# The first chunk of a three-layer cross network brought in and used in two halves

**Profile.** The page is one execution under the profiler, slowest core; times in us unless marked ns, Lnnn a source line. Parts: engine busy times, 40 slices in busy tenths (PEclk is TensorE's granted clock), DMA queues, the critical chain, the costliest instruction groups (busy, mean ns, idle before and its releaser), DMA issues.

```text
span 511.1 us, 5457 instructions
## 1 busy us (share of the span) xinstructions
PE 482.7 (94%) x1632; PEld 304.8 (60%) x1632; DVE 439.0 (86%) x407; ACT 274.5 (54%) x315; POOL 393.4 (77%) x260
## 2 busy tenths in 40 slices
PE   0598899999999999999999999999999999999997
PEld 0135556666575656566665756565666657566656
DVE  0366998999999999999999999999999999996650
ACT  2043756474747566564747485665647474854431
POOL 6886688897988888888989888888889895573430
PEclk9999999999999999999999999999999999999997
DMA  6578717354271818072543618180725436110000
GB/s 225 159 276 331 306 61 269 111 187 189 67 310 29 348 28 344 10 282 94 193 183 99 276 47 329 28 341 18 279 94 198 180 122 252 62 53 0 1 1 0
DMA packets 24243, 81.56 MB, mean 160 GB/s; under 512 B 4961, under 2 KB 16865, under 8 KB 20130
## 3 DMA queue, kind: packets, MB, share of 16 engines
q1 hardware_dynamic: 19762, 80.01, 41.0%
q0 software_dynamic: 4096, 1.06, 2.1%
q10 hardware_dynamic: 368, 0.30, 0.2%
HBM read 76.62 MB, written 4.72 MB: 159 GB/s over the span
## 4 chain that ended last, share of the span: by engine, by line
PE 86%; POOL 4%; DVE 3%; DMA 2%; issue 2%; ACT 2%; ACTq 0%; DVEq 0%
PE y L745 16%; PE side L717 10%; PE side L745 9%; PE side L755 8%; PE side L757 8%; PE side L756 7%; PE y L755 7%; PE y L757 7%; PE y L756 7%; POOL emb L406 3%; PE side L721 3%; PE side L818 2%; POOL low_S L416 1%; DVE rough L500 1%; DMA x_still<-scratch 1%
## 5 line engine op out<-in xcount | busy, mean ns | idle before, releaser
L416 POOL TENSOR_TENSOR low_S<-rough,high_S 128x1024 fp32r<-128x1024 f32 x112 | 265.8, 2399 | 61.5 <-ACT high_S L624 61.2
L406 POOL DMA_INDIRECT emb<-in_tables,rows_sb x128 | 124.6, 973 | 36.7 <-issue 34.4
L624 ACT ACTIVATE high_S<-rough 128x1024 fp32r<-128x1024 f32 x112 | 118.4, 1058 | 53.6 <-DVE rough L500 52.7
L508 DVE TENSOR_TENSOR low_D<-rough_d,high_D 128x1024 fp32r<-128x1024 f32 x64 | 78.3, 1223 | 24.2 <-ACT high_D L624 23.7
L745 PE MATMUL y<-prod,wp_sb 128*128 128x512 f32 x200 | 94.0, 592 | 0.5 <-DVE prod L500 0.5
L500 DVE TENSOR_TENSOR rough<-x_rot,side 128x1024 f32<-128x1024 f32 x64 | 77.6, 1213 | 8.6 <-ACT side L593 8.6
L624 ACT ACTIVATE high_D<-rough_d 128x1024 fp32r<-128x1024 f32 x64 | 65.7, 1027 | 30.3 <-PE side L757 18.5
L593 ACT ACTIVATE kept<-side,cb_sb 64x512 f32<-64x512 f32 x31 | 21.2, 683 | 84.2 <-PE side L757 83.7
L755 PE MATMUL side<-high_S,w_high 128*128 128x512 f32 x120 | 58.9, 490 | 1.9 <-POOL low_S L416 1.8
L717 PE MATMUL side<-prod,w_sb 128*128 128x512 f32 x128 | 57.7, 593 | 2.9 <-DVE prod L480 2.9
L745 PEld LDWEIGHTS y<-prod,wp_sb 128*128 128x128 f32 x200 | 37.7, 189 | 35.6 <-issue 33.0
(11 more groups left out here) (68 smaller groups left out, 651.7 us busy)
## 6 DMA issues: line engine op xcount, KB each, us to landing
x_rot<-scratch SPq DMA_DIRECT2D x15, 2560.0 KB, 12.0
x_rot<-scratch SPq DMA_DIRECT2D x15, 1536.0 KB, 6.2
x_still<-scratch SPq DMA_DIRECT2D x61, 64.0 KB, 1.8
scratch<-emb SPq DMA_DIRECT2D x16, 192.0 KB, 2.0
emb<-in_tables,rows_sb POOLq DMA_INDIRECT x128, 2.3
x_rot<-scratch SPq DMA_DIRECT2D x1, 2048.0 KB, 8.8
x_rot<-scratch SPq DMA_DIRECT2D x2, 768.0 KB, 5.4
x_rot<-in_w_split SPq DMA_DIRECT2D x1, 1408.0 KB, 8.7
```

Source lines behind the costliest of these rows:

```text
L406: nc.gpsimd.indirect_dma_start(out=emb[:, k, j, :], out_offset=None, in_=tables, in_offset=bass.IndirectOffsetOnAxis(ap=rows_sb[:, k, j:j ...
L416: nc.gpsimd.tensor_tensor(low["S"][:, at, :, :], rough[:, slot("rough S", k, layer, g), :, :], high["S"][:, at, :, :].bitcast(F32), ALU.su ...
L508: nc.vector.tensor_tensor(low["D"][:, at, :, :], rough_d[:, :, :], high["D"][:, at, :, :].bitcast(F32), ALU.subtract).then_inc(s_low["D"][ ...
L624: nc.scalar.activation(high[kind][:, slot(f"parts {kind}", k, layer, g), :, :], src, ACT.Copy).then_inc(s_high[layer], 1)
```

**Starting point.**

| | before |
|---|---|
| median of three runs | 513.59 us |
| profiled execution, its own time | 512.9 us |
| its span | 511.1 us |
| TensorE busy | 482.7 us (94%) |
| VectorE busy | 439.0 us (86%) |
| GpSimd busy | 393.4 us (77%) |
| ScalarE busy | 274.5 us (54%) |
| TensorE busy in 34 to 50, 50 to 64, 64 to 100, 100 to 470 us | 13.57, 11.56, 34.90, 370.0 us |
| DMA busy share in 25 to 34 and in 34 to 50 us | 0.94, 0.72 |

**Task.**

```python
def cin(x0, Ws, bs):                      # x0: 512 x 32 fields x 16
    h, xs = x0, []
    for i, W in enumerate(Ws):            # three layers of 128 outputs
        z = (x0[:, :, None, :] * h[:, None, :, :]).reshape(B, F * G, E)   # G rows of h
        y = relu(einsum('oc,bce->boe', W, z) + bs[i][None, :, None])
        x_keep, h = (y[:, :64], y[:, 64:]) if i != 2 else (y, y)
        xs.append(x_keep)
    return sum(concatenate(xs, axis=1), axis=2)

e = stack([tbl_f[ids[:, f]] for f in range(32)], axis=1)
z = cin(e, [W0, W1, W2], [b0, b1, b2])                   # 512 x 256
h = relu(concatenate([z, dense_ctx], 1) @ W_top1 + b_top1)
h = relu(h @ W_top2 + b_top2)
y = h @ W_top3                                           # 512 x 1
```

**Change tried.** Chunk 0 is looked up in two halves of four transfers each, and each half is stored, loaded (five tiles of `x_rot` and `x_still`, 256 columns) and used by layer 0 by itself. In scratch, a half's rows are half as long. The remaining eleven tiles of chunk 0 are asked for, each in two halves, once both halves of the first five have come. The split weights are loaded in two parts: that of layer 1 at the start (six groups of eleven), that of layer 2 (five groups) behind the first load of chunk 1, and it is rounded and split in step 0. Of chunk 2, four look-ups instead of five stand ahead of step 0. TensorE's warming matmuls change from 4 and 4 to 4, 3 and 3.

```diff
+CH, JH = C // 2, JC // 2
...
+        split_at = len([g for l, g in SPLIT if l == 0]) * GT * O
+        W_COLS = [slice(0, split_at), slice(split_at, len(SPLIT) * GT * O)]
...
+        def rounds(i, k):
+            return i + (k != 0)
         def loads(i, k):
-            return 16 * (i + 1)
...
+        def half_rows(hf, row):
+            v = scratch[0, 0:1, :]
+            return v.tensor, v.offset + (hf * ROWS + row) * CH
+        def store_half(eng, hf, at):
+            part, first, times = PIECES[at]
+            n = part.stop - part.start
+            tensor, at_row = half_rows(hf, HALF * first)
+            rows = emb[:, 0, hf * JH:(hf + 1) * JH, :].rearrange("p (a j) e -> p a (j e)", a=1)
+            eng.dma_start(bass.AP(tensor, at_row, [[CH // Q, n], [HALF * 3 * CH, times], [1, CH // Q]]),
+                          rows[part, :, :].to_broadcast([n, times, JH * E])).then_inc(s_halfStore[hf], 16)
+        def load_half_still(eng, hf, quarters):
+            for q in quarters:
+                tensor, at_row = half_rows(hf, STILL[q])
+                eng.dma_start(x_still[F * q:F * q + F, 0, hf * CH:(hf + 1) * CH],
+                              bass.AP(tensor, at_row, [[CH, F], [1, CH]])).then_inc(s_halfStill[hf], 16)
+        def load_half(eng, hf, t0, t1, done):
+            tensor, at_row = half_rows(hf, t0)
+            eng.dma_start(x_rot[:, 0, t0:t1, hf * CH:(hf + 1) * CH],
+                          bass.AP(tensor, at_row, [[CH, P], [CH, t1 - t0], [1, CH]])).then_inc(done, 16)
...
-            sp.dma_start(w_stage, w_split).then_inc(s_stage, 16)
+            sp.dma_start(w_stage[:, W_COLS[0]], w_split[:, W_COLS[0]]).then_inc(s_stage, 16)
...
-            sp.wait_ge(s_gather[0], 16 * JC)
-            store_piece(sp, 0, 0, 0)
-            sp.wait_ge(s_store, stored(0))
-            load(0, 0, 0, GT, s_start[0])
-            load_still(sp, 0, 0, [Q - 1])
-            load(0, 0, GT, T0 + 1, s_start[1])
-            sp.wait_ge(s_start[0], 16)
-            sp.wait_ge(s_still[0], 16 * Q)
-            load(0, 0, T0 + 1, PART_0, s_x[0][0])
-            load(0, 0, PART_0, T, s_x[0][1])
+            for hf in range(2):
+                sp.wait_ge(s_half[hf], 16 * JH)
+                store_half(sp, hf, 0)
+                sp.wait_ge(s_halfStore[hf], 16 * STORES)
+                load_half(sp, hf, 0, GT, s_start[hf][0])
+                load_half_still(sp, hf, [Q - 1])
+                load_half(sp, hf, GT, T0 + 1, s_start[hf][1])
+            for done in s_start[1]:
+                sp.wait_ge(done, 16)
+            sp.wait_ge(s_halfStill[1], 16 * Q)
+            for hf in range(2):
+                load_half(sp, hf, T0 + 1, PART_0, s_rest[0])
+            for hf in range(2):
+                load_half(sp, hf, PART_0, T, s_rest[1])
             store(1, 0, 1)
             sp.wait_ge(s_store, stored(1))
             load_still(sp, 1, 1)
             load(1, 1, 0, PART, s_x[1][0])
+            sp.dma_start(w_stage[:, W_COLS[1]], w_split[:, W_COLS[1]]).then_inc(s_stage, 16)
             load(1, 1, PART, T, s_x[1][1])
             store(2, 0, 2)
@@ -368,7 +420,7 @@
             load_still(sp, 2, 2)
             load(2, 2, 0, PART, s_x[2][0])
-            sp.wait_ge(s_wlow, 1)
+            sp.wait_ge(s_wlow, 2)
             load(2, 2, PART, T, s_x[2][1])
...
-            FIRST_2 = 5
+            FIRST_2 = 4
...
-                look_up(c, range(JC if c < 2 else FIRST_2))
+                if c == 0:
+                    look_up(0, range(JH), s_half[0])
+                    look_up(0, range(JH, JC), s_half[1])
+                else:
+                    look_up(c, range(JC if c < 2 else FIRST_2))
...
+            def split_weights(layer):
+                cols = W_COLS[layer]
+                dve.wait_ge(s_whigh, layer + 1)
+                nc.vector.tensor_tensor(w_low[:, :, :, :].rearrange("p k t o -> p (k t o)")[:, cols], w_stage[:, cols],
+                                        w_high[:, :, :, :].rearrange("p k t o -> p (k t o)")[:, cols].bitcast(F32),
+                                        ALU.subtract).then_inc(s_wlow, 1)
...
+            def layer0_half(hf):
+                cols, done = slice(hf * CH, (hf + 1) * CH), [s_madeHalf, s_made0][hf]
+                still = x_still[:, 0, cols]
+                dve.wait_ge(s_halfStill[hf], 16 * Q)
+                for g in range(NG0 - 1):
+                    dve.wait_ge(s_start[hf][g], 16)
+                    nc.vector.tensor_tensor(prod[:, slot("P", -1, -1, g), :, cols], x_rot[:, 0, GT * g:GT * g + GT, cols],
+                                            still.rearrange("p (a n) -> p a n", a=1).to_broadcast([P, GT, CH]),
+                                            ALU.mult).then_inc(done, 1)
+                dve.wait_ge(done, NG0 - 1)
+                nc.vector.tensor_tensor(still, x_rot[:, 0, T0, cols], still, ALU.mult).then_inc(done, 1)
...
+                        if edge == 0 and g in ((T0 + 1) // GT, PART_0 // GT):
+                            dve.wait_ge(s_rest[g // (PART_0 // GT)], 32)
+                        if g == PART // GT and edge != 0:
+                            dve.wait_ge(s_x[k][1], loads(i, k))
...
                 if edge == 0:
+                    split_weights(1)
...
-            layer0(0, 0, 0, -1)
+            layer0_half(0)
+            layer0_half(1)
+            split_weights(0)
...
+            def round_weights(layer):
+                cols = W_COLS[layer]
+                act.wait_ge(s_stage, 16 * (layer + 1))
+                nc.scalar.activation(w_high[:, :, :, :].rearrange("p k t o -> p (k t o)")[:, cols], w_stage[:, cols],
+                                     ACT.Copy).then_inc(s_whigh, 1)
+            for hf in range(2):
+                act.wait_ge(s_half[hf], 16 * JH)
+                for at in range(1, STORES):
+                    store_half(act, hf, at)
+                act.wait_ge(s_halfStore[hf], 16 * STORES)
+                load_half_still(act, hf, range(Q - 1))
+                if hf == 0:
+                    round_weights(0)
...
                 if edge == 0:
+                    round_weights(1)
                     layer0(1, False)
...
+            def layer0_half(hf):
+                cols, done = slice(hf * CH, (hf + 1) * CH), [s_madeHalf, s_made0][hf]
+                for g in range(NG0):
+                    pe.wait_ge(done, g + 1)
+                    for t in range(GT if g < NG0 - 1 else 1):
+                        moving = prod[:, slot("P", -1, -1, g), t, cols] if g < NG0 - 1 else x_still[:, 0, cols]
+                        mm = nc.tensor.matmul(y[0][:, cols], w0_sb[:, GT * g + t, :], moving,
+                                              start=g == 0 and t == 0, stop=g == NG0 - 1)
+                    if hf:
+                        mm.then_inc(s_used[-1], 1)
...
 
+                    pe.wait_ge(s_wlow, 2)
                     pe.wait_ge(s_kept[1], 1)
...
-            WARM_BEFORE, WARM_BETWEEN = 4, 4
+            WARM_BEFORE, WARM_HALF, WARM_BETWEEN = 4, 3, 3
...
-            pe.wait_ge(s_store, stored(0))
+            pe.wait_ge(s_halfStore[0], 16 * STORES)
             keep_warm(WARM_BEFORE, y[1])
-            layer0(0, 0, True)
+            layer0_half(0)
+            keep_warm(WARM_HALF, y[1])
+            layer0_half(1)
             keep_warm(WARM_BETWEEN, y[1])
             pe.wait_ge(s_wlow, 1)
```

More of the change, by code:

```diff
@@ L225, in dlrm_tower @@
         s_still = [sem(f"s_still{a}") for a in range(SLOTS)]
-        s_start = [sem("s_start0"), sem("s_start1")]
+        s_half = [sem("s_half0"), sem("s_half1")]
+        s_halfStore = [sem("s_halfStore0"), s_store]
+        s_halfStill = [sem("s_halfStill0"), sem("s_halfStill1")]
+        s_start = [[sem(f"s_start{hf}{g}") for g in range(2)] for hf in range(2)]
+        s_rest = [sem("s_rest0"), sem("s_rest1")]
+        s_madeHalf = sem("s_madeHalf")
         s_x = [[sem(f"s_x{a}{b}") for b in range(2)] for a in range(SLOTS)]
@@ L278, in dlrm_tower @@
         HAND = [slice(G, P), slice(0, G)]
+        def rounds(i, k):
+            return i + (k != 0)
         def loads(i, k):
-            return 16 * (i + 1)
+            return 16 * rounds(i, k)
         def stored(c):
@@ L302, in load_still @@
                               scratch[c, STILL[q]:STILL[q] + F, :]).then_inc(s_still[k], 16)
+        PIECES = ((slice(0, P), 0, 3), (slice(0, G), 5, 2), (slice(G, P), 2, 1))
         def store_piece(eng, c, k, at):
-            part, first, times = ((slice(0, P), 0, 3), (slice(0, G), 5, 2), (slice(G, P), 2, 1))[at]
+            part, first, times = PIECES[at]
             n = part.stop - part.start
@@ L317, in _ @@
             sp.dma_start(cb_sb[:, :], cin_bias).then_inc(s_cb, 16)
-            sp.dma_start(w_stage, w_split).then_inc(s_stage, 16)
+            sp.dma_start(w_stage[:, W_COLS[0]], w_split[:, W_COLS[0]]).then_inc(s_stage, 16)
             sp.dma_start(wp_sb[:, :, :, :], w_plain).then_inc(s_wp, 16)
             def store(c, i, k):
```

(42 more changed lines are left out.)

**Effect.** The edit cost 1.2% of the run time.

The changed kernel is slower: 519.33 us median of six runs (518.86 to 520.59) against 513.18 us (511.40 to 515.25), ratio 1.0121 with a 95% interval of 1.0096 to 1.0147. The profiled execution is the slowest of the six, 520.59 us; its span is 518.8 us against 511.1 us. VectorE is as busy as before (440.0 against 439.0 us) and TensorE 3.3 us busier (486.0 against 482.7 us), so of the 7.7 us by which the span grew more than half is waiting.

The account below looks back on a forecast made before the run. The prediction took TensorE to bound the kernel from about 77 us on. Against 513.59 us its terms netted between 1 us later and 2 us earlier: no change, 513.1 us, range 510.3 to 515.3.

Parts of the forecast that it names:

- The second half is there 2 us earlier: At chunk 0's start: the second half, bringing half the bytes, arrives 2 us earlier, allowing 1 us for ScalarE's rounding.
- Layer 1 of chunk 0 begins 4 us earlier: After chunk 0's layer 0: layer 1 could begin about 4 us earlier, near 27.5 us instead of 31.55 us.
- The transfers behind chunk 0's start set the pace: Behind chunk 0's start: following transfers set the pace, so most of the roughly 4 us gain is not kept.
- The rest of chunk 0 ends 1 us earlier, and chunk 1's first load moves by as much: Chunk 0's remaining tiles, in 1 KB pieces, start about 2 us and end 1 us earlier; chunk 1's load comes 1 us earlier.
- the strongest way to a slower kernel: Slow 1 KB pieces end chunk 0's rest 2 us later, pushing loads behind it by 3 us more: about 516.5 us.
- 640 KB ahead of the second load cost 1.9 us, and the delay at ScalarE's copy is 0.9 us: Weights ahead of chunk 1's second load cost about 1.9 us; it ends some 0.9 us later, delaying chunk 2's store and copy.
- The look-up moved behind layer 1's low parts gives some back: Chunk 2's fifth look-up, moved later, lets GpSimd begin 1.25 us earlier, giving back some of the delay.

Follow-up runs that it names:

- three partial repairs together: Changed kernel with all split weights loaded at the start, tiles 8 to 15 of chunk 0 in 8 KB runs, both halves stored before loading: 517.06 us.

**Why the prediction was wrong.**

The forecast was no change, 513.1 us, within 510.3 to 515.3 us; it became 519.33 us. What it had right is where to look: the path runs through chunk 1's loads, the store of chunk 2 and ScalarE's copy of chunk 2's still block, which came 7.64 us late. The sizes on that path were wrong, one of them in sign.

The main cause is that chunk 1's loads, and chunk 2 behind them, arrive later, so that TensorE's steady part starts later. About half of it comes from the halves: with the weights loaded at the start and five look-ups, so that only the halves are left of the change, the kernel took 516.79 us, ratio 1.0051 (1.0024 to 1.0077); chunk 1's first load came 4.04 us late and the copy of chunk 2 4.15 us. The whole change has 1.0121 (1.0096 to 1.0147); the rest comes with the load of the 640 KB of layer 2's split weights between chunk 1's two loads and with the look-up that was moved, together. The place of that load has a price of its own: alone on the kernel before it took 516.50 us, ratio 1.0056 (1.0034 to 1.0077); with that load moved to the start and all else kept it was 512.67 us, ratio 0.9989 (0.9967 to 1.0011). In the changed kernel, with only that load put back to the start, 518.31 us are left, no clear gain: the look-ups of chunk 2 then land last.

- **The second half is there 2 us earlier.** This step failed, in sign, and it is the first that did. The rest of chunk 0, which waits for the second half, was asked for at 26.40 instead of 24.23 us. The queues were issuing the first half's loads until 16.05 us, so the second half's store went out at 16.07 instead of 14.58 us, ScalarE's last part of it at 16.84 us; it was then in flight beside the first half's loads until 21.09 us. With both stores ahead of all loads the rest was asked for 0.96 us earlier and chunk 1's first load came 2.08 us earlier; when the long runs and the early weights were added to that, the load came at 40.95 us again, so how much of the delay is due to this order is not settled.
- **Layer 1 of chunk 0 begins 4 us earlier.** It began 1.36 us earlier (30.19 against 31.55 us), and VectorE then stood for 3.97 us until 38.78 us, since the other tiles were not there.
- **The transfers behind chunk 0's start set the pace.** Before the change they only just kept up. There the chain of waits holds no transfer from 24.25 to 56.11 us; around chunk 1's first product it reads (start, us, what):

```profile
41.91 1.01 DVE low_D L508
43.06 1.22 DVE prod L480
44.41 3.67 PE side L717 x8
```

That product takes the first load of chunk 1, which landed at about 42.9 us (issued at 36.65 us, 6.2 us to landing), by estimate 0.2 us ahead. So compute and transfers ran level: layer 1 started earlier and gained nothing, and transfers that came later cost their whole delay.

- **The rest of chunk 0 ends 1 us earlier, and chunk 1's first load moves by as much.** The rest ended at 38.76 us and not at about 33.4 us (issued at about 24.6 us, 8.8 us to landing), and that load came 4.84 us later. With the halves alone it is 4.04 us, so nearly all of it is theirs. The prediction had named a late end of the rest as the strongest way to a slower kernel, and it came, but not for the reason given: with 2,048 of the 2,816 KB in runs of 8 KB instead of 1 KB the load came 0.88 us earlier and the kernel took 519.85 us. Another part is a trailing end: in 36.8 to 39.7 us the DMA share is 0.10, while SyncE waits for the store of chunk 1. What makes it trail was not tried.
- **640 KB ahead of the second load cost 1.9 us, and the delay at ScalarE's copy is 0.9 us.** The term itself was about right: chunk 1's second load landed 14.9 us after its issue with the 640 KB in the way and 12.4 us with the weights at the start; alone on the kernel before it was 13.4 against 12.1 us. At the store of chunk 2 it made 1.51 us in the changed kernel (16.00 against 14.49 us from chunk 1's first load) and 1.04 us alone on the kernel before (14.14 against 13.10 us). The 0.9 us at the copy was this term less the 1 us that was not gained. Still the load alone costs 3.3 us in time, and the sum does not say why: in the one execution traced, which lay 2.8 us above its median, 3.16 us of the delay stood ahead of the 640 KB. By what way a median execution loses the 3.3 us stays open.
- **The look-up moved behind layer 1's low parts gives some back.** It gave nothing: on the kernel before its ratio is 1.0000. Beside the halves it more likely costs: with four look-ups instead of five the stretch from chunk 1's first load to the store of chunk 2 was 14.49 against 13.19 us.
- **What the sum left out: TensorE's clock.** A wait of 4.45 us ahead of the steady part was followed by 6 us at a granted clock of 0.52, the lower level of 1.2 GHz, where a pass took 0.63 instead of 0.40 us. From the end of the wait to the start of the twelfth pass it was 2.82 us more than before (6.26 against 3.44 us). About half of that came back, as TensorE no longer waited 1.10 us for GpSimd further on (its timeline: start, us, engine, and the wait in front):

```profile
76.87 0.50 PE L755 MATMUL y<-high_S,w_high 128*128 128x512 f32 x1 [1.10 <-POOL low_S L416]
```

This is the kernel before. What is left is the 1.4 us between the copy of chunk 2, 7.64 us late, and TensorE's steady part, 9.05 us late.

The Trainium skill, in "DMA: Bandwidth & Descriptors", section "Issuing engines are not separate DMA queues", says that transfers started by any engine end up on the same 16 DMA engines and interleave there. The trace agrees: look-ups that GpSimd had issued by 50.79 us landed at 57.47 us, when the 4,736 KB that SyncE had asked for at 41.49 to 42.87 us had come in; before the change, behind 4,096 KB, the look-ups took 4.5 us to land in the median instead of 6.6 us.

**What to carry to other kernels.**

Before a start is pipelined in halves, follow the transfers behind it to the first engine that never idles again: time counts only if the last of them comes earlier. Where compute and transfers run level, as here with 0.2 us to spare, a gain needs both to come earlier, and one that comes later is a loss. A bulk load that is moved out of the start is not free because the start got shorter: 640 KB put between two loads of the next chunk cost 3.3 us, and at the start nothing that shows. Undo the parts of a change both ways, out of the new kernel and into the old one. Out of the new one, three partial repairs together gave 2.3 us of the 7.1 us expected, in part since one late transfer hid the next; only the parts alone showed their prices.

**What the runs showed of the hardware.**

- SyncE's issuing can stall: three stores issued right behind four loads in 1 KB pieces took 5.97 us to issue, 2.99 us where two of the loads had runs of 8 KB, and 1.81 us in the kernel before, 6.4 us after its loads.
- A store of 288 KB that was asked for while bulk loads were in flight took longer: the largest part of chunk 1's store, 192 KB, landed 8.5 us after its issue. Before the change it took 2.6 us; the store was asked for later there (31.40 instead of 28.50 us) and had landed earlier (by 34.88 instead of 39.72 us).
- At the end of that stretch, for 2.9 us, the DMA moved 31 GB/s at a share of 0.10, while the kernel waited for the last of chunk 1's store. The windows of the changed kernel (us; busy times of TensorE's matmuls and weight loads, VectorE, ScalarE, GpSimd; granted clock, DMA share, GB/s):

```profile
26.40:36.80 10.40, 8.51 (x26) 4.55 (x26) 7.37 (x7) 5.13 (x6) 7.21 (x5) 1.00 0.92 299
36.80:39.70 2.90, 0.00 (x0) 0.00 (x0) 0.92 (x1) 0.00 (x0) 0.48 (x1) 1.00 0.10 31
```
